# Moving the load of a scan's output within the DMA queue of a Mamba and attention kernel

## What was changed

The order of the issues in SyncE's `step` is changed. The stores of `y_sb` come first in every step. The load of `c_y` for a chain's first tile comes directly behind them, ahead of the loads of `c_s1` and `xs_sb`. The loads for the chain's other three tiles are issued at the end of the step before, behind the load of `c_dx` for the same tile. Semaphore waits, buffers and the lags between the stages (8 and 16 steps) are as before.

```diff
             def step(i):
                 sig, c0 = i - SCAN_LAG, i - C_LAG
+                store_y(sig - 1)
+                if c0 % TPC == 0:
+                    load_y(c0)
                 load_s1(c0)
                 load_xs(sig + 1, 0)
                 load_xs(sig + 1, 1)
-                store_y(sig - 1)
                 load_x(i + 1)
                 load_cx(c0 + 1)
-                load_y(c0)
                 if chain_due(i, 1) is not None:
                     store_b(chain_due(i, 1))
                     load_w(chain_due(i, 1))
                 load_dx(c0 + 1)
+                if (c0 + 1) % TPC:
+                    load_y(c0 + 1)
                 load_wu(c0 - 2)
```

## What the kernel has to compute

```
# block 1, per sequence (64 tokens)
xr, gate = split(x @ W_in.T, 2)
xc = silu(conv4(xr + t_emb) + b_conv)
xn = layernorm(xc) * ln_g + ln_b
Bm, Cm, dt = split(xn @ W_xproj.T, 3)
def step(h, (ad, bd, xt, ct)):
    h = clip(h * ad + bd * xt, -10, 10)      # 16 x 512 states
    return h, ct @ h                         # one row of ys
y = scan(step) + D * xn
x = x + (y * silu(gate)) @ W_out.T
# block 2: x = x + attention(x, modulated q, k, v, w, u weights; 16 heads)
```

## Where the time went without the edit

| | before |
|---|---|
| time, median of three runs | 2093.51 us |
| profiled execution, time | 2103.94 us |
| profiled execution, span | 2102.0 us |
| TensorE busy | 1717.2 us (82%) |
| VectorE busy | 1346.7 us (64%) |
| GpSimd busy | 1224.8 us (58%) |
| ScalarE busy | 1164.4 us (55%) |
| mean granted TensorE clock | 0.888 |

### Its profile

How to read it: one execution, slowest core, us unless ns; L and a number is a source line. 1 busy time by engine, 2 the same in 40 slices (tenths; PEclk the granted TensorE clock), 3 DMA queues, 4 the chain that set the end, 5 groups by cost and what they waited for, 6 DMA issues and landing times. The chain is left out here.

```text
span 2102.0 us, 41471 instructions
## 1 busy us (share of the span) xinstructions
PE 1717.2 (82%) x12460; PEld 1094.0 (52%) x12460; DVE 1346.7 (64%) x2306; ACT 1164.4 (55%) x2921; POOL 1224.8 (58%) x1874
## 2 busy tenths in 40 slices
PE   4339777988898888889888889888889878989775
PEld 4333333555555555556555555555556545555554
DVE  1315766767777777677776767677777767775321
ACT  5455544656666666566665666655666643344432
POOL 0786756766666676666676666666666753322220
PEclk8556889989999999999998999999999999999976
DMA  3023564545555445555454555445555445432110
GB/s 91 29 68 86 121 130 112 122 108 124 122 122 125 110 123 117 124 118 132 114 125 112 124 124 121 112 119 115 123 121 126 113 115 130 113 88 72 60 39 18
DMA packets 222715, 224.27 MB, mean 107 GB/s; under 512 B 54240, under 2 KB 179552, under 8 KB 222496
## 3 DMA queue, kind: packets, MB, share of 16 engines
q1 hardware_dynamic: 222496, 221.62, 44.2%
HBM read 150.36 MB, written 71.17 MB: 105 GB/s over the span
## 5 line engine op out<-in xcount | busy, mean ns | idle before, releaser
L1478 DVE CUSTOM_DVE_ANT_0 gc<-ps_u,gc,hi 128x512 f32<-128x512 f32 x1008 | 779.3, 805 | 87.8 <-PE ps_u L874 68.9
L890 PE MATMUL ps_y<-gc,cms 128*32 128x512 f32 x2048 | 304.5, 625 | 6.6 <-POOL cms L656 6.5
L1160 ACT ACTIVATE a_tap<-a_xr,conv_w 128x128 f32<-128x128 f32 x768 | 246.1, 401 | 17.0 <-DVE a_xr L1410 15.4
L677 POOL TENSOR_TENSOR c_yd<-c_dx,c_y 128x512 f32<-128x512 f32 x64 | 81.1, 1268 | 293.1 <-issue 293.1
L1538 DVE TENSOR_REDUCE c_mx<-ps 128x8 f32<-128x512 f32 x128 | 82.5, 686 | 221.1 <-PE ps L995 221.1
L874 PE MATMUL ps_u<-xs_sb,stage 64*128 64x512 bf16 x1024 | 195.1, 430 | 20.9 <-issue 13.3
L928 PE MATMUL ps<-ident,c_yg 128*128 128x128 f32 x256 | 56.6, 360 | 178.1 <-POOL c_yg L685 178.1
L1246 ACT ACTIVATE c_ygT<-ps 128x512 f32<-128x512 f32 x64 | 38.3, 598 | 294.1 <-PE ps L928 294.1
L534 POOL TENSOR_TENSOR a_tap<-a_tap 128x512 f32<-128x512 f32 x128 | 163.3, 1276 | 34.6 <-ACT a_tap L1160 34.6
L937 PE MATMUL ps<-WoutT,c_ygT 128*128 128x256 f32 x512 | 161.0, 468 | 1.6 <-ACT c_ygT L1246 1.6
L928 PEld LDWEIGHTS ps<-ident,c_yg 128*128 128x128 f32 x256 | 36.3, 178 | 232.2 <-POOL c_yg L685 227.2
(11 more groups left out here) (168 smaller groups left out, 3755.1 us busy)
## 6 DMA issues: line engine op xcount, KB each, us to landing
xs_sb<-xn_parts SPq DMA_DIRECT2D x256, 192.0 KB
xn_parts<-a_parts SPq DMA_DIRECT2D x128, 192.0 KB, 3.0
skip_d_xn<-a_dx SPq DMA_DIRECT2D x64, 256.0 KB, 2.0
xs_sb<-xn_parts SPq DMA_DIRECT2D x128, 128.0 KB
scan_out<-y_sb SPq DMA_DIRECT2D x256, 64.0 KB
c_dx<-skip_d_xn SPq DMA_DIRECT2D x64, 256.0 KB, 2.8
c_y<-scan_out SPq DMA_DIRECT2D x64, 256.0 KB, 5.3
c_wu<-style_rows SPq DMA_DIRECT2D x128, 128.0 KB, 3.1
```

What stands on the lines that cost most here:

```text
L890: pe.matmul(ps_y[quad:quad + 32, :], cms[:, slice_no(*chain_of(sig, r)) % 2, v, r, 32 * u:32 * (u + 1)], gc[r][:, (2 * u + v) % RING, :], ...
L1160: ins = act.activation(a_tap[:, tap, m, :].rearrange("p (r t) -> p r t", r=2), a_xr[:, m, :, tap:tap + S], ACT.Identity, bias=bias, scale= ...
L1478: dve._custom_dve(bass.dve_ops.TENSOR_ADD_SAT, out=gc[r][:, t % RING, :], in0=ps_u[r][t % 2][:, :], in1=before, s0=hi[:, c % 4, col:col + ...
```

## Expected

TensorE was taken to set the pace from the sixteenth step on. Its 178.1 us wait plus near 75 us of clock, together 250 us, would give 1,840; keeping back about 30 us, it predicted 1,870 us, range 1,805 to 1,950.

## Measured

The edit saved 11.0% of the run time.

The kernel after the change takes 1862.23 us (median of four runs, 1858.44 to 1871.36) against 2093.53 us before (median of four). The ratio is 0.8898 with a 95% interval of 0.886 to 0.8936. The profiled execution of after took 1865.9 us, with a span of 1864.0 us. Since the change adds three lines to the file, L928 of before is L931 of after, L995 is L998, L677 is L680 and L600 is L603.

The account below looks back on a forecast made before the run.

Parts of the forecast that it names:

- TensorE sets the pace, and waits for c_yg: From the sixteenth step on, TensorE paces the kernel; its transposes at L928 wait for GpSimd's c_yg, 178.1 us in 53 waits.
- Removing the wait gives 178.1 us: First term, at L928: the change saves TensorE's whole wait for c_yg, 178.1 us.
- The clock gives another 75 us or so: Second term: L928 and L995 run slow after idling; full clock saves some 1.3 us or more a step, 53 times.
- 30 us kept back for new waits, with VectorE as a second pace-setter: About 30 us held back: VectorE ends scan steps about when the scores would; first tiles still pay store, landing and load.
- The three later loads can't be late, and the first tile's part helps too: c_y loads in SyncE's queue: three of four go a step ahead; the fourth no longer waits behind six xs_sb loads.
- A whole step of lead: SyncE's queue: three c_y loads of four are put a whole step ahead, so they can't be late; no separate size given.
- The feared late xs_sb and 2,130 us: Strongest opposing case: xs_sb loads late for the next scan, 10 us or more in 16 steps, about 2,130 us; slower 0.02.
- Nothing new is blocked: SyncE's queue: its wait on c_yd was already made for c_dx, so the moved c_y load blocks nothing new; no size given.

## Review

### Why the prediction was right in its number and wrong in what set the pace

**The main cause.** Before the change a step of the kernel was as long as a loop through GpSimd, the SyncE queue and a DMA. GpSimd's c_yd started, 11.0 us of unbroken GpSimd work led to a_parts, SyncE waited for that and then issued the stores of a_parts, the loads of c_s1 and xs_sb, the stores of y_sb, the loads of a_x and c_x, and last the load of c_y. Its landing released the next c_yd, 28.54 us after the one before in the step read. For a chain's first tile the store of y_sb had to land before that load, too. The change takes the load of c_y out of the end of this chain of issues: three of four are issued a step ahead, and the fourth directly behind the stores. In the middle of the run a step fell from 28.55 to 23.80 us in the mean, and 4.75 us in each of some 50 steps is the 238.0 us between the spans. Two pairs of times show the loop. With 1.02 us of GpSimd work per tile taken out of it, the kernel before fell from 2095.84 to 2036.69 us, 59 of the 65 us taken out; the same cut in the kernel after left 1856.26 us against 1862.23, within the noise. After the change TensorE is busy for 98% of the middle, and its step is 23.21 us where nothing else waits. That it now sets the pace is read from this and from GpSimd's cut; no run changed TensorE's own work in the kernel after.

**"TensorE sets the pace, and waits for c_yg": wrong as to what set the pace.** The wait was real, 178.1 us, and it went to 0.7 us. But a wait of the busiest engine doesn't make it the engine that paces. When part of the waiting was filled with 20 transposes of no use in each of the first 49 tiles of the kernel before, TensorE's own work ran 53 us shorter and the time stayed, 2094.82 us. TensorE had slack: behind the filling it still waited 98.8 us for c_yg, in 50 waits.

**Removing the wait gives 178.1 us: right in size.** The wait fell by 177.4 us. A sum of TensorE's busy time and waits gives the time of the kernel after because TensorE is the last thing left to pace it there; it doesn't say what held the kernel before.

**The clock gives another 75 us or so: the size came out by luck, and the reason holds only in part.** The prediction took what two groups of matmuls lost in one slow step, the transposes of c_yg (L928) and the scores (L995), some 1.3 us, 53 times. But of the 53 steps in which TensorE waited for c_yg, the transposes took 0.97 us or more in 32 and 0.65 to 0.72 us, full speed, in 20, one of them the step after the one read, behind 3.18 us of idling. The two groups got back 49.4 us (56.6 to 42.3 us and 105.1 to 70.0 us), while the output projection behind them (L937), which the prediction left out, got back 31.7 us (161.0 to 129.3 us). Together with small changes elsewhere busy time fell by 73.5 us, with the granted clock at 1.00 (2.4 GHz) in the middle, where it had been 0.50 (1.2 GHz) behind the idling of the slow step read. Two misses nearly cancelled.

Nor was the clock a second gain that could be had by itself: with the idling partly filled in the kernel before, the clock rose from 0.888 to 0.921 and the gain was nothing. It counts only once TensorE is the pace-setter, since it sets how long its own step is. The Trainium skill, "TensorE: Matmul & The Clock Gate", section "What's actually happening", says of the gate that "the default state is throttled, and activity releases the throttle"; the rows at 0.50 behind the idling, and 1.00 without it, agree with that. In the 20 steps at full speed the idling, up to 4.1 us, had not lowered the clock by the time of the transposes.

**30 us kept back for new waits, with VectorE as a second pace-setter: too much, and the wrong place.** Nothing shows VectorE holding TensorE up: it is busy 72% of the span, and no wait of TensorE for it grew by more than 2 us. What came is 14.3 us at ps_u, mostly one short wait of 0.4 to 1.8 us in each chain's step. In the step read it stands at 1067.45, 1.5 us behind the last of eight issues for the scan's weights, while the xs_sb for that step had been issued 15 us ahead. That it is the weights was read from this order of events and wasn't tried.

**The three later loads can't be late, and the first tile's part helps too: right, but the parts don't add.** With the three early loads alone the kernel took 1932.37 us, 16 waits left, so the first tile's part brings 70 us more. With that part alone it took 2217.29 us, 124 us slower than before. Putting the stores first moves the loads of xs_sb back by 3.4 us in the step read, SyncE's wait for the eviction of y_sb included, while the way from their last issue to c_yd shortens by only 1.3 us. The loop runs through both, and in three steps of four it grows to over 30 us.

**A whole step of lead: hardly needed.** With all four loads in their own step, but directly behind the stores and so ahead of xs_sb, the kernel took 1881.87 us. There c_y lands 2.7 us after its issue. The loop is closed in that kernel but only 20.6 us long in the step read, shorter than the 23.2 us that TensorE needs. Its place in the queue is most of the gain, and the lead the last 20 us.

**The feared late xs_sb and 2,130 us: didn't happen.** In the step read those loads are issued 19.6 us behind c_yd (1007.30 to 1026.88), where it was 15.5 us before, and 12.8 us were left between the last of the six issues and their first use (1029.57 to 1042.33). The figure of 2,130 doesn't follow from its own terms either: 10 us in 16 steps are 160 us on top of 2,093, less what the first tiles' own waits give back.

**Nothing new is blocked: so for the load of c_y, not for the stores.** The load of c_y repeats a wait that c_dx made already, as the prediction says. The stores, now first, make SyncE wait for y_sb: 156.2 us in 52 waits, where it was 29.8 us in 12. What this cost TensorE is at most the 14.3 us at ps_u.

### What to carry to other kernels

When the busiest engine waits for the same thing in every step, follow that thing back until it meets itself one step earlier; if this way doesn't pass through the engine, it is a loop of its own, and its length is the step. Shortening the engine's own work then gives nothing (here a ratio of 1.0002), a link of the loop gives nearly its length (here 59 of 65 us), and a DMA issue may be taken out of it, or moved ahead until the loop is shorter than the engine's step. In a queue shared by all transfers the small load that something waits for belongs ahead of the large ones that nobody needs before the next step, and moving one transfer has to be judged with what then stands ahead of the others.

### What the runs showed of the hardware

The same load of 256 KB (c_y) took 2.7 us from issue to landing in the median when it was issued directly behind the four stores of y_sb (64 KB each) and ahead of the six loads of xs_sb (1024 KB together). Issued 1 us behind those loads it took 7.8 us, and issued some 4 to 5 us behind them, with the four stores between, 6.3 us (the first tiles of the chains left out). The shorter time of the two isn't a gain: counted from the end of the issues of xs_sb, the next c_yd started after 10.34 us with the stores between and after 9.03 us without them, in the steps read.

A granted clock raised from 0.888 to 0.921 over the whole run changed the time by a ratio of 1.0002: a higher clock in the profile isn't a faster kernel when the engine isn't the pace-setter.
